# Query-major score products of a small attention: four row blocks in turn, or two and then two

**Profile.** One profiled execution on the slowest core, in us unless ns is written; L12 is line 12 of the kernel. 1 busy time (PEld: TensorE's weight loads), 2 busy tenths in 40 slices (PEclk: granted clock), 3 DMA queues, 4 the chain that ended last, 5 costly groups with the idle time before them and its releaser, 6 DMA issues.

```text
span 141.2 us, 6132 instructions
## 1 busy us (share of the span) xinstructions
PE 133.0 (94%) x2444; PEld 112.7 (80%) x2444; DVE 111.9 (79%) x337; ACT 86.1 (61%) x245; POOL 94.9 (67%) x186
## 2 busy tenths in 40 slices
PE   6879999999999998999999999999999999999861
PEld 2469999999988786888878879889788788788540
DVE  4684596869978578798898898988988988978751
ACT  4375675478878585865946847648558477455110
POOL 3284797996583374678687687696876876773361
PEclk9999999999999999999999999999999999999996
DMA  4678000030000010121311302203113123031102
GB/s 71 156 169 264 10 0 0 0 38 11 0 0 5 5 19 6 18 51 14 63 38 23 60 28 33 59 6 63 48 13 60 37 23 59 7 59 42 37 0 74
DMA packets 24508, 5.89 MB, mean 42 GB/s; under 512 B 20384, under 2 KB 24224, under 8 KB 24480
## 3 DMA queue, kind: packets, MB, share of 16 engines
q1 hardware_dynamic: 24192, 5.37, 18.3%
q10 hardware_dynamic: 288, 0.13, 0.3%
HBM read 2.35 MB, written 2.10 MB: 32 GB/s over the span
## 4 chain that ended last, share of the span: by engine, by line
PE 79%; DVE 7%; POOL 4%; issue 3%; DMA 3%; ACT 1%; SPq 1%; POOLq 0%; DVEq 0%
PE bank L1037 11%; PE bank L954 11%; PE bank L1023 7%; PE bank L1100 6%; PE bank L1076 5%; PE bank L959 5%; PE bank L1081 4%; PE bank L1121 4%; PE bank L1065 3%; DMA wf_raw<-in_W_r 3%; PE bank L1050 2%; PE bank L1134 2%; PE bank L948 2%; PE bank L1104 2%; PE bank L1125 2%
## 5 line engine op out<-in xcount | busy, mean ns | idle before, releaser
L824 DVE TENSOR_REDUCE bank<-bank 128x4 f32<-128x256 f32 x64 | 22.8, 425 | 7.3 <-ACT pT L376 6.9
L376 ACT ACTIVATE pT<-bank 128x256 f32<-128x256 f32 x64 | 19.4, 389 | 2.6 <-PE bank L1050 2.6
L1037 PE MATMUL bank<-qT,xzT 32*128 32x64 f32 x512 | 17.9, 276 | 0.0
L1037 PEld LDWEIGHTS bank<-qT,xzT 32*128 32x128 f32 x512 | 15.7, 186 | 2.7 <-issue 2.7
L695 DVE TENSOR_TENSOR hid_lo<-bank,hid_hi 128x512 fp32r<-128x512 f32 x16 | 11.0, 686 | 7.3 <-ACT bank L344 7.3
L582 POOL TENSOR_TENSOR side_lo<-sideT,side_hi 128x256 fp32r<-128x256 f32 x14 | 10.2, 730 | 8.4 <-ACT sideT L386 8.4
L545 POOL TENSOR_SCALAR xblk<-xh,parity_sb 128x128 f32<-128x128 f32 x32 | 11.6, 375 | 6.0 <-PE bank L1081 4.9
L371 ACT ACTIVATE maxT<-bank 128x128 fp32r<-128x128 f32 x16 | 4.4, 278 | 17.8 <-PE bank L1059 17.8
L593 POOL TENSOR_TENSOR on_lo<-onT,on_hi 128x256 fp32r<-128x256 f32 x14 | 10.3, 736 | 7.1 <-ACT on_hi L390 6.9
L553 POOL TENSOR_TENSOR hb_all<-h_all,bout_bc 128x256 f32<-128x256 f32 x16 | 11.6, 738 | 4.1 <-ACT h_all L348 4.1
L361 ACT ACTIVATE xzT<-bank,parity_sb 128x256 f32<-128x256 f32 x28 | 12.0, 497 | 0.0
(11 more groups left out here) (166 smaller groups left out, 387.2 us busy)
## 6 DMA issues: line engine op xcount, KB each, us to landing
out<-y SPq DMA_DIRECT2D x16, 128.0 KB, 1.7
xblk<-xh SPq DMA_DIRECT2D x32, 32.0 KB, 2.5
wo_raw<-in_W_o SPq DMA_DIRECT2D x1, 512.0 KB, 4.0
wout_raw<-in_W_out SPq DMA_DIRECT2D x1, 256.0 KB, 3.1
fr<-in_wr SPq DMA_DIRECT2D x1, 256.0 KB, 4.1
fi<-in_wi SPq DMA_DIRECT2D x1, 256.0 KB, 4.2
minus_raw<-in_minus_rows SPq DMA_DIRECT2D x1, 128.0 KB, 2.2
bout_bc<-in_b_out SPq DMA_DIRECT2D x1, 128.0 KB, 3.9
```

The lines of the kernel that those rows point to most:

```text
L376: nc.scalar.activation(pT[:, j, :], bank[j][:, D:2 * D], ACT.Exp).then_inc(exp_done, 1)
L824: nc.vector.tensor_reduce(rowmax[:, j, :], bank[j][:, 0:D].rearrange("p (h k) -> p h k", k=TOK), AX_X, ALU.max).then_inc(max_done, 1)
L1037: pe.matmul(bank[j][:, at0:at0 + TOK], xzT[t % 3][rows32, 2 * half + b, :, :].rearrange("p e k -> p (e k)"), qT[t % 3][rows32, half, TOK * ...
```

**Starting point.**

| | before |
|---|---|
| median of 3 runs | 143.12 us (142.89 to 143.4) |
| profiled execution, its own time | 143.03 us |
| span in its profile | 141.2 us |
| TensorE matmul busy | 133.0 us (94%) |
| VectorE busy | 111.9 us (79%) |
| ScalarE busy | 86.1 us (61%) |
| GpSimd busy | 94.9 us (67%) |
| chain that ended last | PE 79%, DVE 7%, POOL 4%, issue 3%, DMA 3% |
| share of that chain in the query-major scores (L1023) | 7% |
| share in the key-major scores (L1037) | 11% |

**Reference program.**

```python
h = tok(x, W_h, b_h, W_o, b_o, W_r, b_r)                   # (32, 64, 256)
n = layernorm(h)
q = einsum('bshd,ed->bshe', n.reshape(32, 64, 16, 16), Wq) # k and v alike
energy = einsum('bqhd,bkhd->bhqk', q, k) / sqrt(256)
attn = softmax(energy, axis=-1)
h = h + einsum('bhqk,bkhd->bqhd', attn, v).reshape(32, 64, 256) @ W_out.T + b_out
h = h + fourier_layer(layernorm(h), w_freq_real, w_freq_imag, bias)
```

**Change tried.** The 16 products are the same, and so are their operands and outputs. Before, the loops were pair of row blocks, half, row block within the pair, column half; now they are half, column half, row block. The semaphore of each bank is raised on the same product as before, the bank's last, which now stands among the last four of the tile for all four banks.

```diff
             def scores(t):
 
-                for pair in ((0, 1), (2, 3)):
-                    for half in range(HALF):
-                        for j in pair:
+                for half in range(HALF):
+                    for b in range(2):
+                        for j in range(QUADS):
                             rows32 = slice(32 * j, 32 * j + 32)
-                            for b in range(2):
-                                last = pe.matmul(bank[j][TOK * b:TOK * b + TOK, half * P:(half + 1) * P],
-                                                 qT[t % 3][rows32, half, TOK * b:TOK * b + TOK],
-                                                 xzT[t % 3][rows32, 2 * half + b, :, :].rearrange("p e k -> p (e k)"),
-                                                 start=True, stop=True)
-                            if half == HALF - 1:
+                            last = pe.matmul(bank[j][TOK * b:TOK * b + TOK, half * P:(half + 1) * P],
+                                             qT[t % 3][rows32, half, TOK * b:TOK * b + TOK],
+                                             xzT[t % 3][rows32, 2 * half + b, :, :].rearrange("p e k -> p (e k)"),
+                                             start=True, stop=True)
+                            if half == HALF - 1 and b == 1:
                                 last.then_inc(scores_done, 1)
```

**Effect.** The edit hardly moved the run time (-0.32%).

The kernel after takes 142.80 us (median of 20 runs; lowest 142.43), the kernel before 143.14 us (20 runs; 142.86 to 143.81). The ratio is 0.9968 with a 95% interval of 0.9958 to 0.9978: faster by 0.31 to 0.60 us, where 1.0 us was forecast. Two of the 20 runs after, 150.86 and 214.37 us, ran at a lower granted clock (0.85 and 0.56) and are left out of the ratio. The span of the profiled execution fell from 141.2 to 141.0 us.

The account below looks back on a forecast made before the run. The prediction took TensorE to bound the kernel and the reorder to remove most of a wait for busy blocks: 0.065 us times 16 tiles, about 1.0 us. It expected 142.1 us, range 141.0 to 143.4.

Parts of the forecast that it names:

- TensorE bounds the pipeline, and what the group loses the step loses: Attention pipeline: unbroken waits between TensorE groups; the query-major scores' 32 instructions hold 0.65 us of a 5.6 us step.
- The hole after the first eight instructions is a wait for blocks still busy, and another order avoids it: Query-major scores: a hole of some 0.07 us, from early returns to busy blocks, should largely go.
- Some 0.065 us a tile, 1.0 us in all: Query-major scores: the gain taken from the hole, 0.065 us times 16 tiles, about 1.0 us.
- Another group of 32 instructions, with narrow weights, takes 0.45 us and bounds the gain at 0.20 us a tile: Query-major scores: the narrow-weight group's 0.45 us, nearest for the issue rate, caps the gain at 0.20 us a tile.
- The loop through VectorE allows at most 0.19 us a step: From sum h to its transposes: TensorE gains at most 0.19 us a step before waiting, under 3 us in all.
- The way to the other side: Query-major scores: shared column half and late semaphores might cost 0.05 us a tile, giving 143.9 us; chance of slower 0.16.

**Why the prediction had the direction right and the size wrong.**

The main cause of the measured 0.34 us between the medians: the new order gives the last four of the eight array blocks (32 rows by 64 columns each) their first product four products earlier. Products of the group (a tile's 16, in 32 instructions) are handed to their blocks 6.7 ns apart; in the old order the third and fourth row blocks came in with the ninth product (53 ns after the group's first), in the new one the second column half of all row blocks comes in with the fifth (27 ns). The weight loads in the trace show the same: the fifth of a group starts 53 ns after the first before the change and 27 ns after it. From its first product on, each block works through its four instructions by itself, two for each product, and the group ends when the latest block is through: the next group's first matmul follows the last start of this one by 197 or 198 ns before and after. The group fell from 0.65 to 0.62 us and the step from 5,587 to 5,560 ns; 16 tiles make 0.43 us, within the measured 0.31 to 0.60. The group took 0.62 us in all three orders that give the last block its first product in the eighth place, and 0.65 us in both that give it in the twelfth. An order that gives the last block its first product only at the fifteenth product took 0.67 us for the group and 143.60 us, 0.5 more than before, and both the group and the step had been computed from that picture in advance. The trace does not name the block of an instruction: the picture rests on the starts in nine kernels, which are seven orders, one of them with a quarter of the products left out, and the new order with half the columns or half the weights.

Point by point:

- *TensorE bounds the pipeline, and what the group loses the step loses.* Right. 0.027 us went from the group and 0.027 us from the step; VectorE's sum h still ended 0.19 us ahead of the transposes that read it.
- *The hole after the first eight instructions is a wait for blocks still busy, and another order avoids it.* This step failed. The hole was not removed: nothing starts for 87 ns before the change (73 to 160 ns after the group's first start) and for 113 ns after it (47 to 160). Eight instructions looked like the four products of one pair and one half; they are the first instructions of all eight blocks and so no sign of an idle block. Both orders had every block at work by then; the hole is each block streaming its columns. With 64 columns streamed in place of 128 the instructions of a block came 59 ns apart in place of 109 and the group fell to 0.42 us; in no order of the 16 products did a block's second instruction start before 160 ns. Nor does a return to a busy block cost anything: an order that has all eight blocks at work after eight products and then returns at once to those reached last took 142.71 us. That the sign came out right was luck: the order without early returns is also the one that reaches the last blocks sooner.
- *Some 0.065 us a tile, 1.0 us in all.* Mis-sized for that reason: the term is 0.027 us a tile, the difference between two first places in the order, and not a share of the hole.
- *Another group of 32 instructions, with narrow weights, takes 0.45 us and bounds the gain at 0.20 us a tile.* True but of no use: that group streams 64 columns an instruction and not 128, so that its time says little of this one. With 64 columns this group took 0.42 us.
- *The loop through VectorE allows at most 0.19 us a step.* Not reached by the change, and not the tightest bound (16 times 0.19 us is also 3.04 us and not less than 3). With half of the columns left out, 0.20 us went from each group, 3.2 us in all, but 2.2 us from the time. The trace of that run puts the missing 1.0 us elsewhere: TensorE's transposes of xh, the normalized input of a tile, started 0.06 to 0.08 us after GpSimd had written it, 0.13 to 0.15 us in the kernel after, and the stretch from just ahead of them to the next scores was 1.1 us longer in all; the rest of a tile's work, the transposes of h among it, lost at most about 0.1 us.
- *The way to the other side: successive products that share a column half, and four signals at the end, cost 0.05 us a tile.* Not seen. An order in which successive products alternate between column halves ran as fast (142.79 us) as the new one, in which four in a row share a column half and all four signals come with the last four products.

In the Trainium skill, the page "TensorEngine Tiling (Array Packing)" says under "Key Properties" that tiles work independently and run weight loads and matmuls in parallel; the trace agrees, as its starts are read here: with a quarter of the products left out, four blocks went through four instructions (starts to 398 ns) while the other four went through two (53 and 214 ns). The page "TensorE: Matmul & The Clock Gate" of the Trainium skill says under "The mechanism" that matmuls on different tiles start about 4 ns apart and that matmuls start and end strictly in program order. Here successive products started 6.7 ns apart, and the measurement decides. Strict program order does not fit the run in which each block gets both its products at once, as read here: by 93 ns all eight blocks had begun, although each block's second product stands in the order ahead of the next block's first.

**What to carry to other kernels.**

When small products on several blocks of the array share a group, count how soon each block gets its first product: in this kernel the group lasted that delay plus the chain of the block reached last, and returning to a busy block cost nothing. Before an interval without starts is called a wait that another order avoids, count how many blocks are already at work; here all were, and fewer columns for each block shortened it (109 to 59 ns a burst), while no order did. A loop order was then worth its places in the order times the hand-out interval (here 4 x 6.7 ns a tile), and no more.

**What the runs showed of the hardware that was not expected.**

As the starts are read here, an instruction of 128 fp32 columns held its block for about 109 ns at the full granted clock (1.00 in the rows, the 2.4 GHz level), one of 64 columns for 59 ns; with only four of the eight blocks left at work the 109 ns were 108. A product is two such instructions. Products went out 6.7 ns apart, past blocks that were busy. The first step of a block was longer, 160 ns; halving the weight columns moved that step alone, to 133 ns.
